# An LSTM loop without transfers: GpSimd copies its rows and weights, and the projection moves one step earlier

## The diff under test

- SyncE issues no transfer inside the loop. GpSimd copies rows of `xp` to `xq` (`feed`), and the two weight blocks to `wc` and, once in ten turns, the inputs to `zc` (`piece`), with `tensor_copy`. The semaphores count 1 in place of 16.
- TensorE runs `project` behind `place_x` of s = 3, and in its old place behind s = 4 a new `fill`: four products of 96 columns from `wh` into unused PSUM columns, whose values nothing reads.
- VectorE adds the piece's bias ahead of `new_c` of s = 4, not at the end of the turn. The `drain` and the signal `l_pf` behind it are gone, and so is TensorE's wait for `l_ev` in s = 0: GpSimd waits for `l_ev` now, before it overwrites `wc`.

```diff
 # SyncE: feed, piece, block_of and the loop that calls them are removed
-                    def feed(h, par, t0):
-                        sp.wait_ge(l_xf[h], 1)
-                        sp.sem_inc(l_xf[h], -1)
-                        sp.dma_start(xq[h][:], xp[:, par, ds(t0 + HB[0] * h, HB[h]), 0:GT]).then_inc(l_x[h], 16)
...
 # TensorE
                     def project():
-                        pe.wait_ge(l_w, 32)
-                        pe.sem_inc(l_w, -32)
+                        pe.wait_ge(l_w, 1)
+                        pe.sem_inc(l_w, -1)
...
+                    def fill(h):
+                        for q in range(4):
+                            pe.matmul(p_g[h][2][32 * q:32 * q + 32, 384:480], wh[:, 0, 32 * q:32 * q + 32], wh[:, 0, 0:96],
+                                      start=False, stop=True, skip_group_check=True)
...
                             for k in range(KC):
-                                if s == 0 and k == 1:
-                                    pe.wait_ge(l_ev, 1)
-                                    pe.sem_inc(l_ev, -1)
                                 gate(6 + k, 0)
                                 gate(6 + k, 1).then_inc(l_g[2 + k], 1)
                             if u == 0:
-                                pe.wait_ge(l_x[1 - h], 16)
-                                pe.sem_inc(l_x[1 - h], -16)
+                                pe.wait_ge(l_x[1 - h], 1)
+                                pe.sem_inc(l_x[1 - h], -1)
...
                                 place_x(1 - h, 2)
                                 place_x(1 - h, 3).then_inc(l_xf[1 - h], 1)
+                                if h == 1:
+                                    project()
                             else:
-                                project()
+                                fill(1 - h)
...
 # VectorE, one turn
+                            if s == TS - 1:
+                                dve.wait_ge(l_pd, 1)
+                                dve.sem_inc(l_pd, -1)
+                                dve.tensor_scalar(xp[:, par, :, ds(g, 1)].rearrange("p t c -> p (t c)"), p_g[0][3][:, 384:384 + PT], gbias[:, ds(g, 1)],
+                                                  None, ALU.add).then_inc(l_ev, 1)
                             dve.wait_ge(l_s[0], s + 1)
                             new_c(0)
...
-                        dve.wait_ge(l_pd, 1)
-                        dve.sem_inc(l_pd, -1)
-                        dve.tensor_scalar(xp[:, par, :, ds(g, 1)].rearrange("p t c -> p (t c)"), p_g[0][3][:, 384:384 + PT], gbias[:, ds(g, 1)], None,
-                                          ALU.add).then_inc(l_ev, 1)
-                        dve.drain().then_inc(l_pf, 1)
                         for q in l_s + [l_o0, l_tc1]:
                             dve.sem_inc(q, -TS)
...
 # GpSimd
+                    def feed(h, par, t0):
+                        pool.wait_ge(l_xf[h], 1)
+                        pool.sem_inc(l_xf[h], -1)
+                        pool.tensor_copy(xq[h][:], xp[:, par, ds(t0 + HB[0] * h, HB[h]), 0:GT]).then_inc(l_x[h], 1)
+
+                    def piece(g, t0=None):
+                        if t0 is not None:
+                            pool.tensor_copy(zc[:], hist[:, :, ds(t0, PT)])
+                            g = 0
+                        for k in range(KC):
+                            m = pool.tensor_copy(wc[:, k * 128:(k + 1) * 128], wi[:, ds(g, 1), k * 128:(k + 1) * 128].rearrange("p a c -> p (a c)"))
+                        m.then_inc(l_w, 1)
+
+                    def turn_of(par, i, g, last=False, final=False):
                         keep(1, i * TS)
+                        feed(0, (1 - par) if last else par, 0 if last else (g + 1) * TS)
+                        if not final:
+                            feed(1, (1 - par) if last else par, 0 if last else (g + 1) * TS)
                         keep(0, i * TS + HB[1])
+                        pool.wait_ge(l_ev, 1)
+                        pool.sem_inc(l_ev, -1)
+
+                    def block_of(par, i0, t0):
+                        with pool.Fori(0, PG - 1) as g:
+                            turn_of(par, i0 + g, g)
+                            piece(g + 1)
+                        turn_of(par, i0 + (PG - 1), None, last=True, final=(t0 is None))
+                        if t0 is not None:
+                            piece(0, t0)
```

More of the change, by code:

```diff
@@ L1411, in gps_kernel @@
                 wc, zc = sb(sub, "wc", [128, KC * 128]), sb(sub, "zc", [128, KC, PT])
-                l_w, l_pd, l_ev, l_pf = sem("l_w"), sem("l_pd"), sem("l_ev"), sem("l_pf")
+                l_w, l_pd, l_ev = sem("l_w"), sem("l_pd"), sem("l_ev")
                 ring = sb(sub, "ring", [128, TS, KC])
@@ L1483, in _ @@
                             sp.dma_start(fb[:, l, :], v[0].rearrange("(k p) -> p k", p=128)).then_inc(o_in, 16)
[L1484 to L1495, removed]
                 @block.tensor
@@ L1516, in project @@
                         m.then_inc(l_pd, 1)
+                    def fill(h):
+                        for q in range(4):
+                            pe.matmul(p_g[h][2][32 * q:32 * q + 32, 384:480], wh[:, 0, 32 * q:32 * q + 32], wh[:, 0, 0:96],
+                                      start=False, stop=True, skip_group_check=True)
                     pe.wait_ge(l_pe, 1)
                     pe.sem_inc(l_pe, -1)
-                    pe.wait_ge(l_x[0], 16)
-                    pe.sem_inc(l_x[0], -16)
+                    pe.wait_ge(l_x[0], 1)
+                    pe.sem_inc(l_x[0], -1)
                     for n in range(4):
@@ L1626, in _ @@
                     dve.nop().then_inc(l_half, 1)
-                    dve.nop().then_inc(l_ev, 1)
-                    dve.nop().then_inc(l_pf, 1)
                     def turn_of(par, g):
@@ L1690, in keep @@
                         pool.tensor_copy(hist_[:, :, ds(to, HB[h])], ring[:, r0:r0 + HB[h], :].rearrange("p t k -> p k t")).then_inc(l_half, 1)
-                    with pool.Fori(0, IT) as i:
+                    def feed(h, par, t0):
[9 more added lines that the diff above has]
+                        m.then_inc(l_w, 1)
@@ new lines, in _ @@
+                    for h in range(2):
+                        pool.tensor_copy(xq[h][:], xp[:, 0, HB[0] * h:HB[0] * h + HB[h], 0:GT]).then_inc(l_x[h], 1)
+                    piece(0, PT)
+                    with pool.Fori(0, NP // 2 - 1) as pair:
+                        for par in range(2):
+                            block_of(par, pair * (2 * PG) + par * PG, pair * (2 * PT) + (par + 2) * PT)
+                    block_of(0, (NP - 3) * PG, (NP - 1) * PT)
+                    block_of(1, (NP - 2) * PG, 0)
@@ L1695, in _ @@
+                    block_of(0, (NP - 1) * PG, None)
+                    for h in range(2):
+                        pool.wait_ge(l_xf[h], 1)
+                        pool.sem_inc(l_xf[h], -1)
                     keep(1, IT * TS)
```

## The program it belongs to

```python
x_proj = jnp.einsum('btd,gd->btg', x, W_ih) + b_ih + b_hh
def step(carry, xp):
    h, c = carry
    gates = xp + h @ W_hh.T
    i, f, g, o = jnp.split(gates, 4, axis=-1)
    c = jax.nn.sigmoid(f) * c + jax.nn.sigmoid(i) * jnp.tanh(g)
    h = jax.nn.sigmoid(o) * jnp.tanh(c)
    return ((h, c), h)
_, hs = jax.lax.scan(step, (h0, c0), jnp.swapaxes(x_proj, 0, 1))
```

## Where the time went without the edit

| what | value |
|---|---|
| time, median of 3 runs (lowest to highest) | 14843.93 us (14834.27 to 14849.58) |
| time of the profiled execution / its span | 14843.73 us / 14841.9 us |
| busy PE / PEld / DVE / ACT / POOL, share of the span | 85% / 76% / 46% / 47% / 20% |
| in 5000 to 10000 us: busy PE / DVE / ACT / POOL | 4362.37 / 1909.54 / 2134.88 / 207.87 us |
| in 5000 to 10000 us: granted TensorE clock / DMA share | 1.00 / 0.09 |
| L1534, recurrent products: PE busy (records) | 8261.2 us (800000) |
| L1504, place_x: PE busy (records) | 1669.9 us (80032) |
| PE at L1534 waiting for DVE `ring` L1643 | 1193.3 us |
| DVE at `new_c` L1636 waiting for ACT `cell` L1578 | 6030.6 us |

### One profiled run, no edit

One profiled execution on the slowest core, in us unless ns is written; L12 is line 12 of the kernel. 1 busy time (PEld: TensorE's weight loads), 2 busy tenths in 40 slices (PEclk: granted clock), 3 DMA queues, 4 the chain that ended last, 5 costly groups with the idle time before them and its releaser, 6 DMA issues. The chain is left out here.

```text
span 14841.9 us, 1994306 instructions
## 1 busy us (share of the span) xinstructions
PE 12561.2 (85%) x912840; PEld 11310.3 (76%) x912840; DVE 6853.2 (46%) x48256; ACT 6949.8 (47%) x42397; POOL 2908.4 (20%) x4502
## 2 busy tenths in 40 slices
PE   3888888858888888888888888888888888888887
PEld 2777777747777777777777777777777777777776
DVE  5777777764333333333333333333333333333335
ACT  2666676744444444444444444444444444444443
POOL 5777777750000000000000000000000000000000
PEclk7999999979999999999999999999999999999998
DMA  4666666650000000000000000000000000000001
GB/s 103 179 167 178 168 174 173 170 129 18 17 17 17 17 17 17 17 17 17 17 17 17 17 17 17 17 17 17 17 17 17 17 17 17 17 17 17 17 17 29
DMA packets 1555082, 738.11 MB, mean 50 GB/s; under 512 B 1096952, under 2 KB 1477274, under 8 KB 1542685
## 3 DMA queue, kind: packets, MB, share of 16 engines
q1 hardware_dynamic: 1319152, 488.42, 13.6%
q0 software_dynamic: 221600, 223.50, 6.5%
q10 hardware_dynamic: 14182, 24.55, 0.6%
HBM read 286.01 MB, written 252.14 MB: 36 GB/s over the span
## 5 line engine op out<-in xcount | busy, mean ns | idle before, releaser
L1534 PE MATMUL p_g<-ring,wh 128*32 128x16 f32 x800000 | 8261.2, 185 | 1399.7 <-DVE ring L1643 1193.3
L1534 PEld LDWEIGHTS p_g<-ring,wh 128*32 128x32 f32 x800000 | 7643.5, 109 | 2082.8 <-DVE ring L1643 1854.4
L1578 ACT ACTIVATE cell<-p_g 128x3 f32<-128x3 f32 x12500 | 2180.0, 174 | 5840.6 <-PE p_g L1534 5815.4
L1636 DVE CUSTOM_DVE_ANT_1 cj<-cell 128x4 f32<-128x4 f32 x12500 | 1971.0, 163 | 6031.8 <-ACT cell L1578 6030.6
L1690 POOL COPY held<-ring 128x6 f32 x2501 | 471.4, 188 | 11021.5 <-POOLq L1689 11021.5
L436 POOL DMA_INDIRECT eb<-node_tab,eidx x1650 | 2183.7, 1323 | 625.0 <-issue 457.0
L1504 PE MATMUL p_g<-xq,idn 128*32 128x24 f32 (+3 forms) x80032 | 1669.9, 189 | 62.7 <-PEq L1521 11.1
L1582 ACT ACTIVATE tc<-cell 128x1 f32<-128x1 f32 x6250 | 1225.6, 196 | 620.6 <-DVE cell L1636 620.6
L1504 PEld LDWEIGHTS p_g<-xq,idn 128*32 128x32 f32 x80032 | 1310.1, 109 | 234.8 <-issue 13.1
L1643 DVE SCALAR_TENSOR_TENSOR ring<-og,p_g 128x1 f32<-128x1 f32 x6250 | 972.0, 156 | 496.7 <-ACT p_g L1582 15.9
L1643 DVE SCALAR_TENSOR_TENSOR ring<-p_g,tc 128x1 f32<-128x1 f32 x6250 | 987.5, 158 | 396.8 <-ACT p_g L1586 271.0
(11 more groups left out here) (241 smaller groups left out, 7537.2 us busy)
## 6 DMA issues: line engine op xcount, KB each, us to landing
wc<-wi SPq DMA_DIRECT2D x2250, 64.0 KB
edge_tab<-eb SPq DMA_DIRECT2D x96, 1133.1 KB
edge_tab<-eb SPq DMA_DIRECT2D x96, 793.2 KB
eb<-node_tab,eidx POOLq DMA_INDIRECT x1650
q_tab<-x SPq DMA_DIRECT2D x100, 250.0 KB, 4.0
xq<-xp SPq DMA_DIRECT2D x1251, 8.0 KB, 1.9
xq<-xp SPq DMA_DIRECT2D x1250, 12.0 KB, 1.9
wc<-wi SPq DMA_DIRECT2D x125, 128.0 KB
```

The costliest lines, as they stand in the source:

```text
L1534: m = pe.matmul(to[32 * q:32 * q + 32], wh[:, k, D * q + 32 * c:D * q + 32 * c + 32], ring[:, (s - 1) % TS, k:k + 1].broadcast_to([128, w] ...
L1578: act.activation(cell[:, s, k, 0:6:2], gate_at(h, u, k)[:, :, 0], ACT.Tanh).then_inc(l_s[k], 1)
L1636: dve.tensor_tensor_reduce(cj[:, k, :].rearrange("p (a b) -> p a b", a=2), cell[:, s, k, 0:4].rearrange("p (a b) -> p a b", a=2), cell[:, ...
```

## Forecast, written ahead of the run

Bound by each step's chain of TensorE's products, ScalarE's tanh and VectorE's cell and hidden state; -0.5 + 0.37 = -0.13 us a turn, times 1250 about -160 us, gave 14700 us, range 14530 to 14880.

## On the chip

Change in run time: -5.2%.

The main point first: the gain is about five times the one forecast. The kernel after takes 14066.31 us (median of 4 runs, 14062.25 to 14074.61), beside 14843.22 us before: a ratio of 0.9478, 95% interval 0.9461 to 0.9494. That is 777 us less, 0.62 us in each of 1250 turns. The range of the prediction ended at 14530 us.

The account below looks back on a forecast made before the run.

Parts of the forecast that it names:

- What the moved bias gives back: Bias moved from the turn's end into the fifth step, where VectorE idles: 0.5 us a turn back, bounds 0.31 and 0.66.
- The jump and the semaphore resets: Turn's end, slower case: they are nearly all of 1.01 us, only 0.31 us returns; 14980 us, slower given 0.18.
- What the projection costs behind the fourth step: On TensorE, its 0.39 us length delays the fifth step's start by 0.33 to 0.39 us every turn; 0.37 us in the sum.
- no slack: TensorE behind the fourth step: input placement ends at 9003.45, hidden state at 9003.42, next products start at 9003.48.
- What the transfers cost: SyncE's transfers in the loop held nothing up in the rows read; their replacement put at zero, give or take 0.05 us.
- What GpSimd's copies cost: GpSimd has most of the turn for four more copies: zero, give or take 0.05 us; slower case, VectorE slowed 0.03 us.

## Review

### Why the prediction was wrong

The direction was right, the size was not: 14700 us was forecast, 14066.31 us came. The forecast added three terms for each of the 1250 turns. The main cause of the measured gain is the first of them, VectorE's late start in the first step of a turn: putting the work at the turn's end back costs 593 of the 777 us. The miss lies in the other two, the projection's price and the transfers'. (Each time below was measured beside the kernel before, and differences between two kernels are differences of their gains over it. A burst is the 128 recurrent matmul records of a step.)

- **What the moved bias gives back: 0.5 us forecast, 0.47 us measured, after the cost of a collision that came with it.** Before, VectorE added the bias, drained and took the loop's jump at the turn's end, and the first step took 2.30 us where others took 1.65 us; after, it takes 1.71 us. With bias, drain and TensorE's wait put back at the end and all else as after, the kernel took 14665.25 us, 593 us more than after. With the move made alone and the transfers kept it took 14239.66 us, 610 us less than before, of the 777 us. This term was right. In the kernel with the bias put back GpSimd's weight copies run at another time and do not meet VectorE's work, so the 0.47 us are what is left after the collision (last point, 0.11 us); without it the term is 0.58 us, an estimate from the two. The jump and the semaphore resets, feared as the larger part, no longer hold the chain up once the bias and the drain are out of their way: VectorE starts 0.03 us after the gates. How much of it the bias, the drain and the wait carry each was not separated.
- **What the projection costs behind the fourth step: 0.33 to 0.39 us forecast, 0.056 us measured.** This is the larger miss. The forecast charged the whole busy time of the matmuls. Matmul records overlap, and their ends reach past the moment at which TensorE takes the next weights: in the trace after, the projection's end at 9005.75, and the next products' weight loads begin at 9005.51. The starts of the weight loads tell the issue time: the projection's begin 0.17 us before those of the next products. With the projection's products made twice the kernel took 203 us more than after, 0.16 us a turn. And "no slack" was read from the same busy times. In the trace before, the input placement that precedes the projection has its weight loads over at 9003.36, and the next begin at 9003.47:

```profile
9003.11 0.25 PEld L1504 LDWEIGHTS p_g<-xq,idn 128*32 128x32 f32 x16
9003.47 1.20 PEld L1534 LDWEIGHTS p_g<-ring,wh 128*32 128x32 f32 x128
```

So about 0.11 us were free, and 0.17 - 0.11 = 0.06 us is an estimate of what is left to pay. It shows in the fifth step, which takes 1.71 us for 1.65 us with the projection ahead of it and no copies beside it; the fourth stays at 1.65 us. The Trainium skill, Perfetto Trace Analysis, section Identifying the Most-Contended Engine, says that matmul busy time is not a good measure of how close TensorE is to its roofline, because the instructions are pipelined. It is not a good price either: the doubled projection cost 0.16 us for 0.38 us of busy time.
- **What the transfers cost: zero forecast, 0.20 us measured.** No row showed an engine that waited for a transfer, and none did. The rows that the forecast read cover the fourth, the fifth and the first step; the loss lies in the second and third, 1.73 and 1.78 us in the mean of the trace before, where 1.65 us is usual. With the copies on GpSimd made alone, projection and bias left in place, the kernel took 14594.95 us, 254 us less, and both steps took 1.65 us. The loss comes with the transfers and not from a wait for them: with the copies kept and transfers of the same sizes issued again that nothing reads, the kernel took 391 us more than after, and the bursts grew from 1.30 to 1.39 and from 1.35 to 1.46 us. The sign was in the trace before, as a 1.50 us burst in the third step, and the forecast passed over it. The Trainium skill, SBUF — State Buffer, section Who interferes with whom, says that DMA never contends with a compute engine. That section is on the ports of SBUF; for this loop's time the measurement decides, and transfers were not free. TensorE stops in short pauses of its weight loads, and the moving of data does not explain them all: with unused transfers they stand 0.33 to 0.42 us ahead of a transfer's first packet, and in two of three the trace shows no data on the move.
- **What GpSimd's copies cost: at most 0.05 us allowed, 0.11 us measured.** Two weight copies fall on `new_c`, VectorE's making of the cell state, in the fifth step, which then takes 0.27 us for 0.16 us. With those copies cut to one column in nine of ten turns the kernel took 13937.94 us, 128 us less than after. The same section of the Trainium skill says that a VectorE instruction with two SBUF inputs contends with a GpSimd one that reads SBUF; `new_c` has two, and its longest record is 167 ns before and 292 ns after, so the trace agrees.

From the kernel before to the one after in steps, as the runs have it: copies alone -254 us, projection and fill moved +70 us, bias, drain and wait moved -593 us (the collision's cost is in it), together -777 us. The forecast had 0, +460 and -625 us (0, 0.37 and 0.5 us times 1250).

What stays open: what in a transfer makes TensorE's weight loads pause before its data move, and why the 8 KB transfers do it nowhere in the run with the unused ones. The unused transfers cost 0.31 us a turn where the real ones had cost 0.13 us beside the moved projection (14239.66 us with the transfers, after with the copies). Part of that is the collision just named, which only the copies have: 0.13 + 0.10 = 0.23 us is the transfers' share then, an estimate (128 us are 0.10 us in each of the 1250 turns). The rest may depend on when in the turn the transfers start, and so on how many pauses fall into TensorE's work; it was not tried.

### What to carry to other kernels

In a chain of short steps, price work behind a step by when the next weight load can start, not by matmul busy time, and find the slack from weight loads as well. Compare all steps of a turn, and equal bursts in them, not only the steps that the change touches: one that is 0.1 us longer than its like is a cost even where no wait names it. Put an engine's extra work where it idles in mid-turn, not at the end of a loop body, where it pushes back the jump and what follows it: that was worth 0.47 us a turn here.

### What was not expected of the hardware

- Transfers within SBUF that no compute engine waits for slowed TensorE's stream: bursts of 128 records went from 1.30 to 1.39 us and from 1.35 to 1.46 us, a placement of 16 records from 0.34 to 0.47 us, 391 us in all, while the mean of a recurrent product stayed at 185 ns. The time lies in pauses of 0.09 to 0.10 us between two weight loads.
- These pauses stand 0.33 to 0.42 us ahead of the transfer's first packet in the trace, one for each transfer of 64 KB and of 12 KB with unused transfers, and none for those of 8 KB.
- Two GpSimd copies of 128 columns, 0.52 us together, held up a VectorE instruction of 4 elements for 0.11 us (0.27 us for 0.16).
- Eight f32 products of 50 columns cost 0.16 us when added to the chain, less than half of their 0.38 us of busy time.
